# Low parts of V computed by ScalarE and GpSimd in every head instead of by VectorE

## The edit

In the even heads 2 to 12 the 24 low parts of V are no longer computed by VectorE. ScalarE writes a scaled float32 copy of the bank into SBUF after the high part, and GpSimd subtracts the high part from that copy, as in head 0. The bank is free for TensorE after the scaled copy instead of after the low part. The one copy buffer is shared by all four quarters, so that each scaled copy waits for the subtraction before it. GpSimd's subtraction stands in its program behind the low part of the probabilities of that slot.

```diff
@@ misc_free
             elif kind == "v":
-                if h == 2:
-                    pe.wait_ge(v_scaled, (i + h // 2) * NC4 + c + 1)
-                else:
-                    pe.wait_ge(v_lo, (i + h // 2) * NC4 + c + 1)
+                pe.wait_ge(v_scaled, (i + h // 2) * NC4 + c + 1)
@@
-        def v_low(v, i, h, c, bank=None):
-            bank = misc[:, 0:512] if bank is None else bank
-            q = i + h // 2
-            v.wait_ge(v_hi, NC4 * q + c + 1)
-            n = 2 * (NT * q + 4 * c)
-            v.scalar_tensor_tensor(v16[:, n:n + 8, D + 1:2 * D + 1], bank.rearrange("p (n d) -> p n d", d=D), V_SCALE,
-                                   v16[:, n:n + 8, 0:D], ALU.mult, ALU.subtract).then_inc(v_lo, 1)
@@ slot, engine "act"
-                    if use[0] == "v" and h == 0:
+                    if use[0] == "v":
                         v_scale(eng, i, use[1], use[2])
@@ slot, engine "pool"
-                if use and use[0] == "v" and h == 0:
+                if use and use[0] == "v":
                     v_rest(eng, i, use[1], use[2])
@@ slot, engine "dve"
-                if use and use[0] != "wt" and not (use[0] == "v" and h == 0):
-                    {"proj": qk_low, "mt": keep_max, "tr": keep_out, "v": v_low}[use[0]](eng, i, use[1], use[2])
+                if use and use[0] not in ("wt", "v"):
+                    {"proj": qk_low, "mt": keep_max, "tr": keep_out}[use[0]](eng, i, use[1], use[2])
```

## The computation

```python
v = jnp.einsum('btc,hcd->bhtd', x, Wv)
scores = jnp.einsum('bhtd,bhsd->bhts', q, k) * scale + bias[None]
causal = jnp.tril(jnp.ones((Tq, Tq), dtype=bool))
scores = jnp.where(causal[None, None], scores, jnp.float32(-jnp.inf))
w = jax.nn.softmax(scores, axis=-1)
out = jnp.einsum('bhts,bhsd->bhtd', w, v)
out = jnp.transpose(out, (0, 2, 1, 3)).reshape(x.shape[0], Tq, H * D)
return out @ Wp + bp
```

## Where the time went without the edit

| What | Value |
|---|---|
| Time, median of 3 runs (lowest to highest) | 836.91 us (835.81 to 837.65) |
| The profiled execution: its time, its span | 835.33 us, 833.5 us |
| Mean granted TensorE clock, share of full speed | 0.981 |
| TensorE matmul busy | 775.3 us (93%) |
| VectorE busy | 666.8 us (80%) |
| ScalarE busy | 676.2 us (81%) |
| GpSimd busy | 662.8 us (80%) |
| Chain that ended last, by engine | PE 62%, DVE 19%, DMA 6%, issue 5%, POOL 3% |

### Its profile

One profiled execution on the slowest core, in us unless ns is written; L12 is line 12 of the kernel. 1 busy time (PEld: TensorE's weight loads), 2 busy tenths in 40 slices (PEclk: granted clock), 3 DMA queues, 4 the chain that ended last, 5 costly groups with the idle time before them and its releaser, 6 DMA issues.

```text
span 833.5 us, 27726 instructions
## 1 busy us (share of the span) xinstructions
PE 775.3 (93%) x11092; PEld 632.5 (76%) x11092; DVE 666.8 (80%) x1548; ACT 676.2 (81%) x868; POOL 662.8 (80%) x428
## 2 busy tenths in 40 slices
PE   5689999999999999999999999999999999999875
PEld 3357777878788788878887777877877778998664
DVE  5798899888987888779878988798788886248984
ACT  5578888888788888988888888888888888877674
POOL 6478888979798898888878988898879799863442
PEclk9699999999999999999999999999999999999987
DMA  7551211213131212131304040312213120000000
GB/s 215 143 135 34 77 48 50 72 41 81 40 82 40 76 47 75 46 76 36 86 8 113 8 112 9 91 30 58 64 41 81 40 79 8 3 2 2 1 26 26
DMA packets 68682, 47.99 MB, mean 58 GB/s; under 512 B 43692, under 2 KB 54028, under 8 KB 68556
## 3 DMA queue, kind: packets, MB, share of 16 engines
q1 hardware_dynamic: 67168, 45.35, 20.9%
q10 hardware_dynamic: 1388, 0.85, 0.4%
HBM read 11.36 MB, written 1.15 MB: 15 GB/s over the span
## 4 chain that ended last, share of the span: by engine, by line
PE 62%; DVE 19%; DMA 6%; issue 5%; POOL 3%; SPq 2%; ACT 2%; ACTq 0%; DVEq 0%; POOLq 0%
PE max_scores L518 11%; PE scoresT L554 10%; PE scoresT L555 9%; PE out_acc L576 6%; PE out_acc L581 6%; DVE max_parts L718 6%; PE out_acc L579 6%; PE misc L492 3%; PE max_scores L846 3%; DMA score_operands<-max_scratch 2%; POOL probs_parts L699 2%; PE misc L502 2%; DMA score_operands<-qk_lo 2%; DVE qk_lo L705 2%; DMA max_scratch<-max_rows 1%
## 5 line engine op out<-in xcount | busy, mean ns | idle before, releaser
L699 POOL TENSOR_TENSOR probs_parts<-probs,probs_parts 128x1024 f16<-128x1024 f32 (+1 forms) x320 | 586.2, 1855 | 91.8 <-ACT probs_parts L678 90.6
L718 DVE TENSOR_REDUCE max_parts<-max_scores 128x1 f32<-128x512 f32 (+3 forms) x578 | 371.0, 653 | 63.6 <-PE max_scores L523 29.8
L671 ACT ACTIVATE probs<-scoresT 128x1024 f32<-128x1024 f32 (+1 forms) x320 | 286.2, 894 | 90.1 <-DVE scoresT L660 50.3
L678 ACT ACTIVATE probs_parts<-probs 128x1024 f16<-128x1024 f32 (+1 forms) x320 | 295.3, 923 | 0.0
L554 PE MATMUL scoresT<-score_operands 128*128 128x256 f16 (+1 forms) x1152 | 261.7, 266 | 6.2 <-DMA score_operands<-max_scratch 6.2
L555 PE MATMUL scoresT<-score_operands 128*128 128x256 f16 (+1 forms) x1152 | 255.0, 266 | 0.0
L576 PE MATMUL out_acc<-v_head,probs_parts 128*128 128x65 f16 x2176 | 235.2, 192 | 2.6 <-POOL probs_parts L699 0.6
L579 PE MATMUL out_acc<-v_head,probs_parts 128*128 128x65 f16 x2176 | 235.5, 192 | 0.0
L581 PE MATMUL out_acc<-v_head,probs_parts 128*128 128x64 f16 x2176 | 234.9, 194 | 0.0
L518 PE MATMUL max_scores<-score_operands 128*128 128x512 f16 (+3 forms) x640 | 216.6, 351 | 19.4 <-DVE max_parts L718 15.4
L576 PEld LDWEIGHTS out_acc<-v_head,probs_parts 128*128 128x128 f16 x2176 | 205.3, 98 | 20.3 <-issue 7.9
(11 more groups left out here) (191 smaller groups left out, 764.2 us busy)
## 6 DMA issues: line engine op xcount, KB each, us to landing
v_head<-v_then_out SPq DMA_DIRECT2D x16, 520.0 KB, 5.1
score_operands<-qk_hi SPq DMA_DIRECT2D x32, 256.0 KB, 3.3
score_operands<-qk_lo SPq DMA_DIRECT2D x64, 128.0 KB, 3.0
score_operands<-qk_hi SPq DMA_DIRECT2D x62, 128.0 KB, 3.1
score_operands<-max_scratch SPq DMA_DIRECT2D x31, 128.0 KB, 2.8
probs<-band_scratch SPq DMA_DIRECT2D x1, 1152.0 KB, 6.0
probs_parts<-band_scratch SPq DMA_DIRECT2D x1, 1152.0 KB, 6.1
x_tokens<-in_L_attn_x_dram SPq DMA_DIRECT2D x4, 256.0 KB, 4.1
```

Source lines behind the costliest of these rows:

```text
L671: act.activation(pr[:, g % NR, 0:n], st[g % 2][:, 0:n], ACT.Exp, scale=exp_scale).then_inc(exp_done, 1)
L678: act.activation(ph[g % 4][:, 0:n], pr[:, g % NR, 0:n], ACT.Copy).then_inc(hi_done, 1)
L699: pool.tensor_tensor(pl[g % 4][:, 0:n], pr[:, g % NR, 0:n], ph[g % 4][:, 0:n], ALU.subtract).then_inc(lo_done, 1)
L718: v.tensor_reduce(dst, src, AX.X, ALU.max).then_inc(mx_reduced, 1)
```

## Expected

The prediction took TensorE to bound the even heads 2 to 12. GpSimd's lateness, 3.6 us, less 2.2 us from the earlier bank release (1.2) and VectorE's relief (1), gave 1.4 us slower, 838.3 us, between 834.0 and 843.0.

## On the chip

Run time stayed within half a per cent, up by 0.32%.

The changed kernel took 838.27 us (median of 14 runs, 837.38 to 842.12) and the kernel before 836.3 us (median of 14 runs on the same chip, 833.91 to 840.01). The ratio is 1.0032, with a 95% interval of 1.0018 to 1.0046: by the ratio, slower by about 2.7 us (1.5 to 3.8), while the two medians differ by 2.0 us. The profiled execution has a span of 836.0 us, against 833.5 us.

The account below looks back on a forecast made before the run.

Parts of the forecast that it names:

- TensorE bound, GpSimd nearly full: Even heads 2 to 12: TensorE busy 41.13 of 41.80 us is the bound; GpSimd goes from 36.85 to 41.4 us.
- 0.6 us a head by GpSimd's lateness, 3.6 us: From slot 7, probabilities' low parts come 0.7 to 1.1 us later; 0.6 us a head reaches TensorE, 3.6 us.
- ScalarE "has 2.7 us a head left over, enough": Even heads 2 to 12: ScalarE's added copies, 2.4 us a head, fit into its 2.7 us left over.
- The bank released 0.2 us earlier, 1.2 us in all: At TensorE's weight load, once in each of six heads, the bank is free 0.2 us sooner, saving 1.2 us.
- VectorE's relief worth 1 us: Even heads 2 to 12: taking 16.4 us of low parts from VectorE may give another 1 us.
- The sum: Whole kernel: 3.6 us lost minus 2.2 us gained makes it 1.4 us slower, 838.3 us.
- The strongest way to the other side: Lead hides GpSimd's lateness; maxima's banks release earlier, 0.5 us a head: about 832.7 us; faster by over 0.2%: chance 0.25.

## Looking back

### Why the prediction was right, and which terms were not

**The main cause.** The changed kernel was slower by a ratio of 1.0032, 2.7 us. The change gave GpSimd four subtractions of 1.13 us in each of six heads, and one of them, that of slot 7, falls into a stretch in which GpSimd has no idle time. The next low part of the probabilities comes that much later, and TensorE, the bound, waits for it in slot 10. With GpSimd's subtractions alone, and neither copies nor anything taken from VectorE, the kernel was slower by a ratio of 1.0045 (1.0026 to 1.0063), within the noise no less than with the whole change (1.0018 to 1.0046); an undisturbed head grew by 0.62 us. With the change made in slot 7 alone the ratio was 1.0025 (1.0008 to 1.0041). The second cause is ScalarE's copies, 0.39 us of an undisturbed head, told below.

**TensorE bound, GpSimd nearly full: right, with a stretch taken for a head.** The prediction counted GpSimd at 41.4 us of a head of 41.80 us; the same stretch shows 40.66 us, and TensorE fell from 41.13 to 40.62 us because it had to wait. But the 41.80 us are only most of that head, which took 43.72 us: over the whole of it GpSimd was idle for 6.1 us before and 2.6 us after the change, so that it was less full than the prediction had it.

**0.6 us a head by GpSimd's lateness, 3.6 us: right in size.** The prediction said that the low parts come 0.7 to 1.1 us later from slot 7 on, that the three later subtractions keep them so, that two slots of lead hide most, and that 0.6 us reaches TensorE. In head 4 the low part of group 6 ended 21.82 us after the head's first score matmul before and 22.90 us after it with the change, 1.08 us later, and the product with V that needs it started at 22.40 and at 23.05 us, 0.65 us later: the lead hid 0.43 us, less than half. With the change made in slot 7 alone the undisturbed head was 0.63 us longer, and with it in slots 12 and 14 alone it was shorter. So it is the place of one subtraction, not the total of GpSimd's work: those of slots 12 and 14 cost nothing that shows.

**ScalarE "has 2.7 us a head left over, enough": wrong.** The step took an average over the head for the slack of each slot. From slot 17 on ScalarE runs without a gap, and the copy there makes it late with the high part of Q and K in slot 19. VectorE, whose program has a fixed order and which is itself on the chain of waits there, waits 0.3 us for it in each head (6 times, 1.7 us), where it had waited for nothing. With ScalarE's copies alone the kernel was slower by a ratio of 1.0033 (1.0014 to 1.0052), and an undisturbed head 0.39 us longer. That the copy of slot 17 is the one is read from ScalarE's timeline and from the runs in which slots 7, 12 and 14 had the change without this wait; the quarter of slot 17 alone was not tried. GpSimd's subtraction of slot 17 is not it: the starts of TensorE's next two products with V, in slots 0 and 1 of the head that follows head 4, lie 2.39 us apart in the kernel before, 2.40 us with GpSimd's subtractions alone and 2.80 us with ScalarE's copies alone.

Three rows of the changed kernel's waits between 100 and 720 us show both costs (us in all, times, longest). The first two have no counterpart in the kernel before, and the third was 0.6 us, twice; the same wait of TensorE's weight load went the other way, from 1.6 to 0.8 us:

```profile
DVE qk_lo L694 <- ACT qk_hi L594: 1.7, 6, 0.3
ACT probs L660 <- POOL probs_parts L688: 2.5, 5, 0.6
PE out_acc L573 <- POOL probs_parts L688: 1.9, 5, 0.5
```

**The bank released 0.2 us earlier, 1.2 us in all: right.** It was 0.24 us a head by the starts of the products with V, and with the change in slots 12 and 14 alone the kernel was faster than before by a ratio of 0.9972 (0.9953 to 0.9992).

**VectorE's relief worth 1 us: not seen.** VectorE lost 10.4 us of busy time, though no run took this load away by itself. The three effects on an undisturbed head, 0.62 for GpSimd, 0.39 for ScalarE and 0.25 saved by the bank, add up to 0.76 us, which is all of its growth from 43.55 to 44.31 us; nothing is left for VectorE's relief.

The Trainium skill, "Perfetto Trace Analysis", section "Optimizing Scalar/DVE Operations", says that moving work from VectorE to ScalarE or GpSimd may make sense if VectorE is saturated. The trace agrees with the condition: VectorE, at 33.86 of 41.80 us, was the least busy engine of the head, and by the sum above relief from it was worth nothing.

**The sum: direction right, size half, and the time met by the help of cancelling errors.** The prediction added 1.4 us to 836.91 us and gave 838.3 us; 838.27 us were measured, but against 836.3 us for the kernel before, and the ratio of 1.0032 is 2.7 us. The missed ScalarE term (six times 0.39, 2.3 us) and the relief that did not come (1 us) would have made the sum 4.7 us, which is what six undisturbed heads show (six times 0.76, 4.6 us). That is more than the 3.8 us at which the interval ends, so some 2 us did not show in the time, and the prediction has no term for them: this part of its hit is luck.

The traces show part of where they went. The six changed heads grew by 0.8 us together instead of 4.6, because in the profiled execution of the kernel before heads 8, 10 and 12 were not undisturbed: they took 44.18, 44.73 and 45.38 us. In head 12 TensorE waited 1.7 us for the transfer of the row maxima and began slot 6 late, 14.06 us after the head's first score matmul, where the changed kernel, which had no such wait there, began it at 12.29 us. In such a head GpSimd catches up, so that more work for it costs nothing: the low part of group 6 was then ready 1.62 us before its use, against 0.58 us in head 4. But the waits did not go away. TensorE's waits for transfers between 100 and 720 us, of the row maxima and of Q and K, are 4.5 and 1.4 us in both kernels; with the change they lie in other heads. In head 5 they were 0.2 us before and 1.9 us after, and the odd heads 3 to 13 grew by 1.6 us. Why 4.6 us of undisturbed heads come out as 2.7 us therefore stays open: no run took these waits away, and each kernel has one profiled execution. The same holds for the change in slot 7 alone, which cost 2.1 us by the time (ratio 1.0025) and six times 0.63 us, 3.8 us, by undisturbed heads.

**The strongest way to the other side**, that two slots of lead hide GpSimd's lateness wholly, did not come about, since in slot 10 of head 4 the lead was 0.58 us where the lateness was 1.08 us.

### What to carry to other kernels

Before moving an operation to an engine with idle time, look for the idle time in the slot where the operation lands: the same subtraction cost 0.63 us a head in slot 7 and nothing that shows in slots 12 and 14, and the change made in those two slots alone was the faster kernel (0.9972). An engine's leftover in a head is no slack if it runs without a gap just ahead of what others wait for; price each engine's added work by itself, since a gain (here the earlier release of the bank) can hide in a change that is slower as a whole. A sum that comes out right should be checked term by term.

### What was not expected of the hardware

A VectorE subtraction of 128x512 with both inputs in SBUF took 2.01 to 2.17 us beside a busy GpSimd, where the one with an input in PSUM and the other in SBUF took 0.68 us. It was seen when, in the changed kernel, the subtraction of slot 7 was given back to VectorE, which read ScalarE's copy. The timelines of VectorE and GpSimd in head 4 of that kernel, and the durations of all of GpSimd's low parts in it (ns, least, median, most):

```profile
240.14 2.01 DVE L629 TENSOR_TENSOR v_then_out<-x_channels,v_then_out 128x512 f16<-128x512 f32 x1
```

```profile
239.70 7.39 POOL L695 TENSOR_TENSOR probs_parts<-probs,probs_parts 128x896 f16<-128x896 f32 x4
```

```profile
L695 POOL TENSOR_TENSOR probs_parts<-probs,probs_parts x320: 901/2127/2586, 44.4 to 762.1; 128x1024 f16<-128x1024 f32 x128, 128x384 f16<-128x384 f32 x32
```

GpSimd's first low part here ended at 241.59 us; VectorE's subtraction had started at 240.14 us, ended at 242.15 us, 0.56 us after it, and GpSimd's next low part took 2.58 us instead of 2.13 us.

That both inputs are in SBUF is not enough to make it slow. Near its end the kernel before has a VectorE multiplication of 128x512 with both inputs in SBUF, once while GpSimd did nothing and once beside a low part on GpSimd:

```profile
750.09 0.69 DVE L1137 TENSOR_TENSOR bias_keys<-bias_keys,x_qscale 128x512 f32<-128x512 f32 x1
...
755.78 2.26 DVE L1137 TENSOR_TENSOR bias_keys<-bias_keys,x_qscale 128x512 f32<-128x512 f32 x1
```

```profile
755.22 2.27 POOL L699 TENSOR_TENSOR probs_parts<-probs,probs_parts 128x896 f16<-128x896 f32 x1 [3.38 <-ACT probs_parts L678]
```

Alone it took 0.69 us, beside GpSimd 2.26 us, and it ended 0.55 us after GpSimd's instruction. Both cases look like waiting for the other's whole instruction rather than sharing. The Trainium skill, "SBUF — State Buffer", section "Who interferes with whom", states that a VectorE instruction with two SBUF inputs contends with a GpSimd instruction that reads SBUF, that this contention is an exclusive lock, and that a VectorE instruction with at most one SBUF input, outside the 2-port perf modes, does not contend; these durations agree. With the change VectorE's other work was as fast as before: its maxima, which read PSUM, took 654 ns on average with the change and 653 ns before.
